# A graph network's sorting stage: blocks of 128 sources, positions by mask, a scatter in four parts

## The diff under test

The block size goes from 125 to 128 nodes, so that an edge's place in its block is its low seven bits, which are computed anyway, and the reduction that found its block number is gone. The running totals are scanned chunk by chunk straight from PSUM, each chunk with the last value of the one before. The shift of each block is added in the operation that subtracts the ranks. The final sum over 20 blocks is a tree of additions. Positions are renumbered so that the four tiles of a group lie side by side in DRAM: one partition's four records are then contiguous. The records' three computed columns are written in four parts, and the scatter waits for each part by itself. The turned groups leave from four buffers instead of two, and the stores are issued one group later in SyncE's order. The node table of each layer is read in two halves.

```diff
-BLK = 125
+BLK = P
 BLOCKS = -(-N // BLK)
...
+REC_STARTS = [c * RT // REC_LOADS for c in range(REC_LOADS)]
+HALF_BLOCKS = BLOCKS // 2
+KEEP = 4
...
+        kept_attr = [ex[:, 0, :], ex[:, 1, :], rows[:, 0, :], rows[:, 1, :]]
+        kept_select = [msg[:, 0, :], msg[:, 1, :], rows[:, 2, :], rows[:, 3, :]]
...
-                sp.dma_start(rec[:, part, :], rec_d[:, part, :]).then_inc(rec_in, 16)
+                sp.dma_start(rec[:, part, :], rec_d[:, part, :]).then_inc(rec_in[c], 16)
 
             sp.wait_ge(scattered, RT * 16)
-            groups = perm_d.rearrange("(g j p) r -> g p j r", j=TPG, p=P)
+            groups = perm_d.rearrange("(g p j) r -> g p j r", j=TPG, p=P)
 
             def store_turned(g):
                 sp.wait_ge(perm_kept, g + 1)
-                sp.dma_start(attrp_d[g], ex[0:G1, g % 2, :]).then_inc(perm_stored[g % 2], 16)
-                sp.dma_start(select_d[g], msg[:, g % 2, :]).then_inc(perm_stored[g % 2], 16)
+                sp.dma_start(attrp_d[g], kept_attr[g % KEEP][0:G1, :]).then_inc(perm_stored[g % KEEP], 16)
+                sp.dma_start(select_d[g], kept_select[g % KEEP]).then_inc(perm_stored[g % KEEP], 16)
 
             for g in range(NP_GROUPS):
                 if g >= 3:
                     sp.wait_ge(perm_turned, g - 2)
                 sp.dma_start(read_back[:, g % 3], groups[g]).then_inc(perm_in[g % 3], 16)
-                if g >= 2:
-                    store_turned(g - 2)
-            for g in range(NP_GROUPS - 2, NP_GROUPS):
+                if g >= 3:
+                    store_turned(g - 3)
+            for g in range(NP_GROUPS - 3, NP_GROUPS):
                 store_turned(g)
...
-                sp.dma_start(table.rearrange("p (b f) -> p b f", f=F), table_blocks[half]).then_inc(node_rows_in, 16)
+                for b in (range(0, HALF_BLOCKS), range(HALF_BLOCKS, BLOCKS)):
+                    sp.dma_start(table.rearrange("p (b f) -> p b f", f=F)[:, b.start:b.stop, :],
+                                 table_blocks[half][:, b.start:b.stop, :]).then_inc(node_rows_in, 16)
...
             pool.wait_ge(perm_clear, 16 * CLEARS)
-            pool.wait_ge(rec_set, 2)
-            pool.sem_inc(gate, 1)
             for t in range(RT):
+                if t in REC_STARTS:
+                    pool.wait_ge(rec_set, REC_STARTS.index(t) + 2)
+                    pool.sem_inc(gate, 1)
                 pool.indirect_dma_start(
                     out=perm_d[:, :], out_offset=bass.IndirectOffsetOnAxis(ap=pos_i[:, t:t + 1], axis=0),
                     in_=rec[:, t, :], in_offset=None).then_inc(scattered, 16)
+            pool.wait_ge(table_in, 16 * NCH)
+            pool.memset(rows[:, 0:2, :], 0.0).then_inc(kept_clear, 1)
...
+            for b in range(2, KEEP):
+                pool.wait_ge(perm_stored[b], len(range(b, NP_GROUPS, KEEP)) * 32)
             K = load_passes(pool)
...
             for g in range(NP_GROUPS):
                 act.wait_ge(perm_turned, g + 1)
-                if g >= 2:
-                    act.wait_ge(perm_stored[g % 2], g // 2 * 32)
-                act.copy(ex[0:REC, g % 2, :], ps_h[g % 2][0:REC, :])
-                act.copy(msg[:, g % 2, :], ps_w[g % 2][:, :]).then_inc(perm_kept, 1)
+                if g >= KEEP:
+                    act.wait_ge(perm_stored[g % KEEP], g // KEEP * 32)
+                act.copy(kept_attr[g % KEEP][0:REC, :], ps_h[g % 2][0:REC, :])
+                act.copy(kept_select[g % KEEP], ps_w[g % 2][:, :]).then_inc(perm_kept, 1)
...
-            steps.did(dve.tensor_reduce(block_f, above3[:, 1:BLOCKS, :].rearrange("p b t -> p t b"), AX.X, ALU.add))
-
+            steps.did(dve.tensor_scalar(src_part, src_all[:, :], LOW - 1, None, ALU.bitwise_and))
+            steps.sync()
+            steps.did(dve.tensor_copy(src_low[:, :], src_part))
...
             for c, (first, end) in enumerate(RANK_CHUNKS):
                 dve.wait_ge(rank_sum, c + 1)
-                dve.tensor_copy(total[:, first * RT:end * RT], ps_rank[c % len(ps_rank)][:, 0:(end - first) * RT]
-                                ).then_inc(rank_used, 1)
+                dve.wait_ge(rank_used, c)
+                sums = ps_rank[c % len(ps_rank)][:, 0:(end - first) * RT]
+                carried = running[:, first * RT - 1:first * RT] if c else 0.0
+                dve.tensor_tensor_scan(running[:, first * RT:end * RT], sums, bucket[:, first * RT:end * RT], carried, ALU.add, ALU.max
+                                       ).then_inc(rank_used, 1)
...
-            steps.did(dve.tensor_tensor_scan(running, total, total, 0.0, ALU.add, ALU.max))
...
-            steps.did(dve.tensor_tensor(running3, running3, bucket_shift.unsqueeze(2).broadcast_to(by_block), ALU.add))
...
-                dve.tensor_tensor(running[:, first * RT:end * RT], running[:, first * RT:end * RT],
-                                  ps_rank[i % len(ps_rank)][:, 0:(end - first) * RT], ALU.subtract).then_inc(rank_used, 1)
+                for b in range(first, end):
+                    ranks = ps_rank[i % len(ps_rank)][:, (b - first) * RT:(b - first + 1) * RT]
+                    op = dve.scalar_tensor_tensor(out=running3[:, b, :], in0=running3[:, b, :],
+                                                  scalar=bucket_shift[:, b:b + 1], in1=ranks, op0=ALU.add, op1=ALU.subtract)
+                op.then_inc(rank_used, 1)
...
-            steps.did(dve.tensor_reduce(pos_f, running3.rearrange("p b t -> p t b"), AX.X, ALU.add))
-            steps.sync()
-            dve.tensor_copy(pos_i, pos_f).then_inc(rec_set, 1)
+            left = BLOCKS
+            while left > 1:
+                half, rest = left // 2, left % 2
+                out = running3[:, 0:half, :] if left > 2 else pos_f.unsqueeze(1)
+                steps.did(dve.tensor_tensor(out, running3[:, 0:half, :], running3[:, half + rest:left, :], ALU.add))
+                steps.sync()
+                left = half + rest
+            steps.did(dve.tensor_copy(pos_i, pos_f))
...
+            dve.scalar_tensor_tensor(out=pos_i, in0=tile_i, scalar=1.0 - P, in1=pos_f, op0=ALU.mult, op1=ALU.add
+                                     ).then_inc(rec_set, 1)
...
-            dve.wait_ge(rec_in, 16 * REC_LOADS)
...
+            for c in range(REC_LOADS):
+                first, end = c * RT // REC_LOADS, (c + 1) * RT // REC_LOADS
+                dve.wait_ge(rec_in[c], 16)
+                steps.did(dve.tensor_copy(rec[:, first:end, COL_LOCAL], src_low[:, QT + first:QT + end]))
+                steps.did(dve.tensor_scalar(rec[:, first:end, COL_DST], dst_f[:, QT + first:QT + end], 1.0, None, ALU.add))
+                steps.did(dve.tensor_copy(rec[:, first:end, COL_CUT], cut[:, QT + first:QT + end]))
+                steps.sync()
+                dve.sem_inc(rec_set, 1)
```

More of the change, by code:

```diff
@@ L202, in gnn_program @@
         pos_i, at = after(at, RT)
+        slot_i, at = after(at, RT)
+        tile_i, at = after(at, RT)
+        slot_i, tile_i = slot_i.bitcast(i32), tile_i.bitcast(i32)
         assert at <= ALL
@@ L275, in gnn_program @@
         ends_reduced, cosine_done, ready = sem("ends_reduced"), sem("cosine_done"), sem("ready")
-        length_set, rec_in, perm_clear = sem("length_set"), sem("rec_in"), sem("perm_clear")
+        length_set, rec_in, perm_clear = sem("length_set"), slot_sems("rec_in", REC_LOADS), sem("perm_clear")
         buckets_set, rank_sum, rank_used = sem("buckets_set"), sem("rank_sum"), sem("rank_used")
@@ L280, in gnn_program @@
         perm_in, perm_turned, perm_kept, perm_stored = (slot_sems("perm_in", 3), sem("perm_turned"), sem("perm_kept"),
-                                                        slot_sems("perm_stored", 2))
-        select_set = sem("select_set")
+                                                        slot_sems("perm_stored", KEEP))
+        select_set, kept_clear = sem("select_set"), sem("kept_clear")
         edge_w_in, node_w_in, gin_w_in = sem("edge_w_in"), sem("node_w_in"), sem("gin_w_in")
@@ L466, in _ @@
                 sp.dma_start(read_back[:, g % 3], groups[g]).then_inc(perm_in[g % 3], 16)
-                if g >= 2:
-                    store_turned(g - 2)
-            for g in range(NP_GROUPS - 2, NP_GROUPS):
+                if g >= 3:
+                    store_turned(g - 3)
+            for g in range(NP_GROUPS - 3, NP_GROUPS):
                 store_turned(g)
-            for b in range(2):
-                sp.wait_ge(perm_stored[b], NP_GROUPS // 2 * 32)
+            for b in range(KEEP):
+                sp.wait_ge(perm_stored[b], len(range(b, NP_GROUPS, KEEP)) * 32)
             K = load_passes(sp)
@@ L639, in select_rows @@
                 if u == 0:
-                    pe.wait_ge(node_rows_in, layer * 16 + 16)
+                    pe.wait_ge(node_rows_in, layer * 32 + 32)
                 uses.wait_permuted(picked_done, u - M)
@@ L959, in _ @@
             act.preload_act_table_set("natural_log_exp_and_others")
+            act.wait_ge(kept_clear, 1)
             for g in range(NP_GROUPS):
```

(43 more changed lines are left out.)

## The computation

```python
src = concatenate([_s, _d, arange(2500)])          # 82,500 edges, sorted by dst
for l in range(6):
    W = ssp(edge_attr @ mlp_w1[l] + mlp_b1[l]) @ mlp_w2[l] + mlp_b2[l]
    W = W * C[:, None]                             # C = 0.5 * (cos(edge_weight * pi / 10) + 1)
    msg = (h @ conv_w1[l])[src] * W
    x2 = segment_sum(msg, dst) @ conv_w2[l] + conv_b2[l]
    h = h + (ssp(x2) @ lin_w[l] + lin_b[l])
x = layernorm(x + h)
for l in range(3):
    z = (1 + eps[l]) * h + segment_sum(h[src], dst)
    h = relu(z @ W1[l] + b1[l]) @ W2[l] + b2[l]
x = layernorm(x + h)
```

## The kernel as it stood

| | us |
|---|---|
| median of three runs | 6672.1 |
| the profiled execution | 6670.3 |
| its span | 6668.1 |
| TensorE busy | 4761.9 (71%) |
| VectorE busy | 3026.6 (45%) |
| ScalarE busy | 2175.2 (33%) |
| GpSimd busy | 2995.5 (45%) |
| first scatter begins | 55.98 |
| first record group in, VectorE starts on it (with the reading chained behind the last scatter) | 252.90 |
| GpSimd's last reduction of the preparation begins | 371.89 |

### Its profile

How to read it: one execution, slowest core, us unless ns; L and a number is a source line. 1 busy time by engine, 2 the same in 40 slices (tenths; PEclk the granted TensorE clock), 3 DMA queues, 4 the chain that set the end, 5 groups by cost and what they waited for, 6 DMA issues and landing times.

```text
span 6668.1 us, 88473 instructions
## 1 busy us (share of the span) xinstructions
PE 4761.9 (71%) x24304; PEld 3545.9 (53%) x24576; DVE 3026.6 (45%) x8088; ACT 2175.2 (33%) x3585; POOL 2995.5 (45%) x3159
## 2 busy tenths in 40 slices
PE   0367677777668777777777777767777777777789
PEld 0355555555556555555555555545555555555544
DVE  3234444444445444444544445544444444444432
ACT  0133333333333333333333333323333333333322
POOL 5544444434445535444444454444444444445400
PEclk5777777777777877777777787777777777777799
DMA  4442223232223333232333333223232332233200
GB/s 154 135 141 85 83 85 88 82 88 83 80 81 93 87 87 89 81 86 85 86 89 89 88 88 86 82 84 86 85 86 83 88 89 82 84 88 87 84 16 9
DMA packets 341103, 574.94 MB, mean 86 GB/s; under 512 B 95082, under 2 KB 133428, under 8 KB 339124
## 3 DMA queue, kind: packets, MB, share of 16 engines
q1 hardware_dynamic: 218700, 357.07, 17.4%
q0 software_dynamic: 100160, 203.51, 11.7%
q10 hardware_dynamic: 21928, 11.64, 0.6%
HBM read 524.00 MB, written 47.93 MB: 86 GB/s over the span
## 4 chain that ended last, share of the span: by engine, by line
PE 40%; another core or an unknown queue 26%; issue 13%; DVE 9%; ACT 4%; DVEq 4%; POOL 2%; DMA 2%; SPq 0%; ACTq 0%; POOLq 0%
PE ps_w L654 10%; PE ps_h L747 9%; PE ps_a L669 8%; PE ps_a L666 4%; PE ps_pair L857 3%; POOL permuted L539 2%; PE ps_pair L681 2%; DVE ex_msg L1370 2%; DVEq L332 2%; ACT ps_w L987 1%; DVE aggT L1351 1%; PE ps_a L643 1%; ACT xc L1024 1%; ACT xc L1022 1%
## 5 line engine op out<-in xcount | busy, mean ns | idle before, releaser
L564 POOL DMA_INDIRECT rows<-node_table,src_all x2982 | 2821.5, 946 | 3135.5 <-DVE ex_msg L1370 1926.8
L654 PEld LDWEIGHTS ps_w<-edge_w,hid 128*128 128x128 f32 x8064 | 1331.0, 241 | 1259.1 <-issue 1258.2
L654 PE MATMUL ps_w<-edge_w,hid 128*128 128x128 f32 x8064 | 1385.0, 328 | 694.0 <-ACT ps_w L987 532.2
L1513 DVE SCALAR_TENSOR_TENSOR hid<-xc,ps_h 128x512 f32<-128x512 f32 x1008 | 690.2, 685 | 1871.8 <-remote 1338.4
L1022 ACT ACTIVATE xc<-ps_h 128x512 f32<-128x512 f32 x1008 | 601.2, 596 | 2682.2 <-remote 1387.2
L747 PE MATMUL ps_h<-buffers,edge_w 112*128 112x512 f32 x2016 | 1347.4, 756 | 120.4 <-DVE hid L1513 94.5
L669 PE MATMUL ps_a<-hot,ex_msg 128*128 128x32 f32 x6048 | 958.3, 308 | 526.6 <-issue 283.5
L669 PEld LDWEIGHTS ps_a<-hot,ex_msg 128*128 128x128 f32 x6048 | 891.9, 227 | 581.9 <-issue 571.9
L1024 ACT ACTIVATE xc<-xc,half_col 128x512 f32<-128x512 f32 x1008 | 727.6, 722 | 32.6
L987 ACT COPY ps_w<-seed_rows 128x512 f32<-128x512 f32 x1008 | 591.7, 587 | 405.9 <-DVE ex_msg L1370 343.2
L1358 DVE TENSOR_TENSOR aggT<-aggT,ps_a 128x32 f32 x756 | 140.3, 186 | 931.6 <-remote 665.1
(11 more groups left out here) (226 smaller groups left out, 2783.7 us busy)
## 6 DMA issues: line engine op xcount, KB each, us to landing
buffers<-in_attr SPq DMA_DIRECT2D x756, 224.0 KB
buffers<-src_select SPq DMA_DIRECT2D x252, 256.0 KB
buffers<-attr_permuted SPq DMA_DIRECT2D x252, 224.0 KB
rows<-node_table,src_all POOLq DMA_INDIRECT x2982
src_select<-ex_msg SPq DMA_DIRECT2D x42, 256.0 KB, 3.1
attr_permuted<-ex_msg SPq DMA_DIRECT2D x42, 224.0 KB, 2.6
permuted<-aggT SPq DMA_DIRECT2D x7, 1248.0 KB, 16.5
hid<-permuted SPq DMA_DIRECT2D x42, 208.0 KB, 3.7
```

What stands on the lines that cost most here:

```text
L564: pool.indirect_dma_start(out=rows[:, use % RS, t * F:(t + 1) * F], out_offset=None, in_=table_d[half][:, :], in_offset=bass.IndirectOffse ...
L654: mm = pe.matmul(ps_w[u % 2][:, t * F:(t + 1) * F], hid[:, u % 2, t * P:(t + 1) * P], edge_w[:, EW_W2:EW_W2 + F], start=False, stop=(t == ...
L1513: dve.scalar_tensor_tensor(out=hid[:, i % 2, :], in0=xc[:, i % 2, :], scalar=LOG_MAX, in1=ps_h[i % 2][:, :], op0=ALU.min, op1=ALU.max).the ...
```

## Measured

The kernel now needs 87.4% more time.

The changed kernel takes 12486.0 us (median of ten runs, 12454.81 to 12509.85) against 6656.9 us for the kernel before on the same chip: a ratio of 1.8736, 95% interval 1.869 to 1.8781. It is slower by 5829 us, while all that the diff edits outside one load lasted 372 us.

What follows compares the result with a forecast made beforehand. Preparation stages were taken as bound by record loads, GpSimd's scatter issue, and the groups' read-store loop, then TensorE. Minus 8, minus 19, plus 1 gave 26 us less: 6646 us, range 6610 to 6678.

Steps and rivals of the forecast that it cites:

- The change acts on the preparation alone ... The layers behind it keep their work.: Whole kernel: only the preparation, 5.6% of the span, was to change; the layers' work was to stay the same.
- Scatter begins near 48 us instead of 56, minus 8: Preparation, stage one: fewer VectorE passes and a quarter of the records needed; the untouched cosine ends last, minus 8 us.
- No gain in the scatter: Preparation, stage two: GpSimd issues 148 scatters at 1.30 us each; nothing in the change shortens one, no gain.
- The groups' loop opens and TensorE sets the pace at 2.3 us, minus 19: Preparation, stage three: 42 turned groups go from 2.76 to about 2.3 us each, minus 19 us.
- The first half of the reason: Turned groups: four store buffers and stores one group later take SyncE's wait for ScalarE's copies out of the loop.
- The second half: Turned groups: with the loop open, TensorE sets the pace, about 2.3 us a group.
- Records of 1,664 bytes were to land sooner: Record reads of the turned groups: larger records were to land sooner than 3.7 us; no separate size given.
- GpSimd waits for the stores, plus 1 or 2: After the turned groups: GpSimd's new wait for stores, some 3.2 us to land, may give back 1 or 2 us.
- The sum, 26 us less: Whole kernel: minus 8, minus 19, plus 1, so 26 us less.
- The forecast for one pass, 0.9958: Whole kernel with one pass: the full 28 us less than the kernel before; expected in a follow-up, not the original prediction.
- The rival named for a slower kernel: Turned groups: denser matmuls halve the granted clock, 62 us more, kernel about 6726 us; slower by over 1% given 0.04.

## Looking back

### Why the prediction was wrong

**The main cause.** The change to blocks of 128 sources leaves 68 of the 2500 sources in the last block. Its tiles of 128 edges reach over up to 150 destination nodes, the kernel's window holds 128, and code outside the diff answers with a second pass over all edges in each of the six layers: 5964 gathers instead of 2982, layers 1965 us apart instead of 998. With the number of passes set to 1 by hand and all else of the change kept (a few far edges are then left out of the sums), the kernel took 6609.2 us where the kernel before took 6608.9; with only the block size of the kernel before moved to 128 (and the node table read in two halves, which by itself gave 0.9984 of the time before, 0.9953 to 1.0015) it took 12434 us.

**"The change acts on the preparation alone ... The layers behind it keep their work."** This is the step that failed. The diff edits nothing of the layers' work, but the preparation computes a loop bound for them. The prediction gave the block size no line of its own; it asked how long the operations on the blocks take, and not what value comes out of them. The question could have been answered before the run: 2500 divided by 128 leaves 68, a block with 68 sources has 568 edges where the others have 882 to 1100, and the code compares each tile's reach with 128.

**Scatter begins near 48 us instead of 56, minus 8.** Right: 47.3 us, minus 8.7. ScalarE's cosine ended after the positions were ready (44.5 against 43.8 us) and set the start, as said.

**No gain in the scatter.** Right: GpSimd started a scatter every 1.30 us before, every 1.31 after.

**The groups' loop opens and TensorE sets the pace at 2.3 us, minus 19.** The size was right: from TensorE's first group to the number of passes, 122.4 us (252.8 to 375.2) became 102.1 (244.1 to 346.2), minus 20.3, at 2.29 us a group. The first half of the reason was right as well: in the chain of work that ended last, ScalarE's copies and SyncE's issues of stores fell from 20% to 7%. The second half is not borne out. TensorE is busy 2.03 of the 2.29 us, reads of records still make up 49% of that chain (48% before), and the DMA engines are 94% busy, so the loop through the reads is still there, and that its pace came out at 2.3 us is in part luck. Records of 1,664 bytes were to land sooner, too, and the median read took 4.0 us instead of 3.7. What fell beside them is the DMA engines' time: 0.86 busy x 2.76 us = 2.37 us a group before, 0.94 x 2.29 = 2.15 after, with 416 bytes to a record read before and 1,664 after. The Trainium skill (DMA: Bandwidth & Descriptors, Specifications) gives 512 bytes as the least transfer for full rate. The rows agree in direction, but all the other traffic of the loop is in both numbers, and no run varied the size alone.

**GpSimd waits for the stores, plus 1 or 2.** Right in size, by luck: its first gather came 2.5 us after the number of passes was computed (375.2 to 377.7) and now comes 4.4 us after it (346.2 to 350.6). But GpSimd waits for the stores before it reads the number of passes, and it read that 0.4 us after it was computed (346.6), where the kernel before took 0.3. So the stores held nothing up; the 1.9 us arose between that read and the gather, and no row says by what.

**The sum, 26 us less.** The number of passes is ready 29.0 us earlier and the first gather starts 27.1 us earlier, as good as forecast. But even with one pass the total did not follow. With blocks of 125 put back, the kernel began its layers 28 us earlier and took 1.0025 of the time before (1.0006 to 1.0045); with the node table in one read besides, on another chip, 0.9986 (0.9961 to 1.0010). The forecast for one pass, 0.9958, lies below both intervals, below the second only just. The node table in halves, alone in the kernel before, gave 0.9984 (0.9953 to 1.0015), so there it is not the reason; in the changed kernel that was not tested on one chip. In the six profiles with one pass, all that follows the number of passes lasted between 6223 and 6300 us, a spread in which a gain of 28 cannot be seen. Whether the layers take it back, and which part of them, was not found.

**The rival named for a slower kernel.** It was to be a granted clock falling from 1.00 to 0.50 under denser matmuls while the groups are turned. In the 70 us in question (260 to 330) the clock stayed at 1.00 with TensorE busy for 62.3 of them. The rival was sought among durations; the true one was a count.

### What to carry to other kernels

When a kernel computes a loop bound or a branch from its data, every constant that shapes the data is part of the layers' cost, whatever code the diff touches: look for values loaded into registers, and work out what they become for the real inputs, the remainder above all. A size that divides the problem evenly (20 x 125) may be there for the remainder's sake; the kernel before had room from 98 to 128, blocks of 127 used it up to 121 and cost nothing, and 128 fell over the edge. When a time nearly doubles, compare instruction counts first: exact doubles of counts with equal durations are a loop, not contention.

### What the runs showed of the hardware

VectorE was held up while GpSimd cleared memory. GpSimd's 16 memsets (1.6 us each) overlap the first groups, and VectorE's copies of 4 columns, 0.17 us later on, take 1.52 us, about as long as a memset. Timeline of the kernel after, VectorE, before and behind the end of the memsets:

```profile
249.30 1.52 DVE L1315 COPY rows<-hid 128x4 f32<-128x4 f32 x1
249.37 1.47 DVE L1316 COPY pcut<-hid 128x4 f32<-128x4 f32 x1
249.44 3.10 DVE L1318 TENSOR_SCALAR xc<-iota,hid 128x128 f32<-128x128 int16 x4
...
272.16 0.17 DVE L1315 COPY rows<-hid 128x4 f32<-128x4 f32 x1 [2.25 <-DMA hid<-permuted]
272.24 0.16 DVE L1316 COPY pcut<-hid 128x4 f32<-128x4 f32 x1
272.31 0.87 DVE L1318 TENSOR_SCALAR xc<-iota,hid 128x128 f32<-128x128 int16 x4
```

In the profile of the kernel before with the node table in halves, VectorE did not get in between the memsets even once. Its timeline:

```profile
250.65 22.85 POOL L548 MEMSET counts<- 128x1661 f32 x16 [1.32 <-DMA permuted<-counts]
253.49 20.04 DVE L1286 COPY rows<-hid 128x4 f32<-128x4 f32 x1 [185.53 <-DMA hid<-permuted]
253.56 19.97 DVE L1287 COPY pcut<-hid 128x4 f32<-128x4 f32 x1
253.63 20.41 DVE L1289 TENSOR_SCALAR xc<-iota,hid 128x128 f32<-128x128 int16 x4
```

A copy of 128x4 elements took 20.04 us, until the row of memsets (22.85 / 16 = 1.43 us each) had ended, and that profile sets its number of passes at 392.5 us where the kernel before sets it at 375.2. The Trainium skill (SBUF — State Buffer, SBUF: two separate sides) describes a port pair that GpSimd shares with some of VectorE's instructions as an exclusive lock, held for a whole instruction. The 1.52 us of the first timeline agree with that, one memset long; the 20.04 us show in addition that in one execution the side that waited lost every turn of a back-to-back row. With blocks of 127 besides, the same kernel had no copy above 1.53 us, so the cost of such a row beside VectorE's work can differ between profiles of all but the same program. It did not show in the whole: the execution with the copy of 20.04 us took 6665.0 us, where the median of its kernel is 6669.0. No run here moved the memsets away.
